# Two graph layers in one pass over the adjacency matrix: row scaling two tiles later, separate semaphores for the late low parts

## The chip, the cores and the metric

The kernel runs on one core of one Trainium2 chip. The metric is the time of one execution on the device in microseconds (us). A profiled execution also has a span, from its first to its last instruction. The engines are named as the profile names them: PE (matrix engine; PEld its weight loads), DVE (vector engine), ACT (scalar engine), POOL (GpSimd), SP (the queue that issues the tile loads). POOL also issues DMAs, in order with its own instructions.

## The reference

`adj` is 8192 x 8192 in fp32, `x` is 8192 x 128; both layers use the same `adj`.

```python
def layer0(x, adj, W, b):
    neigh = adj @ x
    return x @ W[:, :128].T + neigh @ W[:, 128:].T + b

def layer1(H, A, W, b):
    A_t = A + eye(n)
    D = A_t.sum(axis=1)
    D_inv = where(D > 0, D ** -0.5, 0)
    HW = H @ W.T + b
    return relu((D_inv[:, None] * A_t * D_inv[None, :]) @ HW)

x = layernorm(x + layer0(x, adj, W0, b0))
x = layernorm(x + layer1(x, adj, W1, b1))
```

## The kernel before, in words

The matrix is cut into 16 x 16 tiles of 512 x 512 (1 MB each). Each of the 416 steps of `STEPS` loads one tile into one of four buffers (`raw`, by SP, L185), and splits it: ACT rounds it to the high part `a_hi` (L214), DVE subtracts to get the low part `a_lo` (L337). Both parts have two buffers. PE multiplies the high part with the high and low part of a weight (L572, 8 matmuls of 512 columns), then the low part with the high weight (L578, 4 matmuls).

A step's kind says which weight: F uses `z` (x projected for layer 0), D uses `z` and `g` (the scaled rows of layer 1) on the same tile and so takes PE twice as long, L and X use `g` alone. Block row `row` of layer 0 is done at step `END0[row]`: 15, 31, 47, 63, then every 20, 24 and 28 steps, the last, row 15, at 350. From row 4 on, D and L steps are mixed in; behind the end of rows 4 to 7 eight F steps follow, behind rows 8 to 10 one L and eight F, behind rows 11 to 14 one L and four F. What follows counts steps from a row's end as +1, +2 and so on.

After a row's end: PE adds x's own part (L586) and turns the row (L594); ACT copies it; at +3 DVE measures it (`measure`, L350 to L356) and POOL computes the powers (`powers`, L453 to L463: a sum, `pow_out`, then three small steps, the last giving `g_scale`). At +5 DVE multiplies the row with `g_scale` (`scale_g`, L360) into `wide`; at +6 ACT rounds that to `g_hi` (L239) and DVE takes the rest `g_lo` (L366); at +7 DVE normalises the row to `x1` (`normalise`, L373, four instructions), POOL stores x1 to DRAM (L471) and loads the next block of x^T into `wide` (L475). Every engine runs its part of a step in program order; DVE first takes the low part of a step and then what hangs on it:

```python
for row in ended0(t - 5):
    scale_g(row)
for row in ended0(t - 6):
    rest_of_g(row)
for row in ended0(t - 7):
    normalise(row)
```

Layer 1's row sums need all `g`, so they are gathered in parts. The D steps of a row (sums `own`) and the 24 groups of four L steps (sums `late`, groups 0 to 23) are "low parts" that are stored in DRAM (`low_spill`): ACT or DVE copies a sum out of PSUM (`copy_own`; `copy_late`, L377 to L381, which waits until the group before has landed, since there is one copy buffer), POOL stores it (`store_own`, `store_late`, L486, adding in DRAM). The last X steps, 352 to 415, add columns 12 to 15 to each row. `last_steps` gives their order by hand for rows 0 to 2.

While row 15 runs, the room of `z` becomes free slice by slice, and POOL loads x1 (`x1_back_in`, L491) and the low parts (`low_back_in`, L499) into it. `held` lists the step of row 15 that uses slice `col` last. Low parts 3, 7 and 11 (`full`) wait for late groups 21, 22 and 23, and by their first argument for `END0[NB - 1]`, the end of row 15. All these loads count on one semaphore, `s_back`.

For each row of the last steps DVE adds the low part (`add_low`, L389), PE projects (L608), ACT takes the relu (L249), DVE adds x1 (`residual`, L400) and measures (L402), POOL computes powers (L506 to L516), ACT normalises (L257), POOL stores. `add_low(0)` waits for all 31 loads on `s_back`; the later rows then need no such wait.

Of the kernel before, what the change touches and what calls it, by code (L numbers as in the profile page):

```python
# [39 lines left out]
def last_steps():  # L40

    c = NB - SB
    head = [(0, c), (0, c + 1), (0, c + 2), (1, c), (1, c + 1), (1, c + 2), (0, c + 3), (2, c), (1, c + 3),
            (2, c + 1), (2, c + 2), (2, c + 3)]
    return [("X", *at) for at in head + [(i, j) for i in range(3, NB) for j in range(c, NB)]]


# [6 lines left out]

LATE = [t for t, (kind, _, _) in enumerate(STEPS) if kind == "L"]
GROUPS = [LATE[n:n + SB] for n in range(0, len(LATE), SB)]
DIAGONAL = [t for t, (kind, i, j) in enumerate(STEPS) if kind in "LX" and i == j]


def two_layers(nc, tiles, x_t, w0_t, w1_t, b0, b1, eye, out):  # L60
# [6 lines left out]

    def ended0(t):
        return [row for row in range(NB) if END0[row] == t]

    def owned(t):
        return [row for row in OWN if OWN[row] == t]
# [8 lines left out]
    with ctx:  # L81
# [6 lines left out]
        def sem(name):  # L88
            return ctx.enter_context(nc.semaphore(name))
# [69 lines left out]
        s_x1, s_x1st = sem("x1_ready"), sem("x1_stored")  # L159
        s_own, s_ownst = sem("own_low_copied"), sem("own_low_stored")  # L160
        s_sum, s_latest = sem("late_low_copied"), sem("late_low_stored")
        s_back, s_x1last = sem("x1_and_low_back"), sem("last_x1_moved")
        s_acc, s_pj, s_relu = sem("row_sum_ready"), sem("row_projected"), sem("relu_ready")
        s_res, s_stat2, s_rstd2 = sem("residual_added"), sem("last_stats_ready"), sem("last_powers_ready")
        s_y = sem("y_ready")
# [33 lines left out]
        @block.scalar  # L199
        def _(act):  # L200
            def round_z(j):
                act.wait_ge(s_zp, j + 1)
                nc.scalar.activation(z_hi[:, j, :, 0:LAST], ps_z[j % len(ps_z)][:, :, 0:LAST], ACT.Copy
                                     ).then_inc(s_zh, 1)

            def round_tile(t):
                n = t % RAW
                act.wait_ge(s_raw[n], 16 * (t // RAW + 1))
                if t in DIAGONAL:
                    act.wait_ge(s_diag, DIAGONAL.index(t) + 1)  # L210
                if t >= 2:
                    act.wait_ge(s_hifree, t - 1)
                    act.wait_ge(s_lo, t - 1)
                nc.scalar.activation(a_hi[:, t % 2, :, :],  # L214
                                     raw[:, n * TILE:(n + 1) * TILE].rearrange("p (c m) -> p c m", c=KC),
                                     ACT.Copy).then_inc(s_hi, 1)

            def copy_row(row):
                act.wait_ge(s_row, row + 1)
                nc.scalar.activation(acc_t[:, :], acc[row % 2][:, :], ACT.Identity, bias=b0_col[:, 0:1]  # L220
                                     ).then_inc(s_oa, 1)

            def copy_own(row):
                act.wait_ge(s_lofree, OWN[row] + 1)
                if row == SB:
                    act.wait_ge(s_w1, 1)
                else:
                    act.wait_ge(s_ownst, 16 * (row - SB))
                nc.scalar.activation(low_own[:, :], own[:, :], ACT.Copy).then_inc(s_own, 1)

            def fetch_h(row):
                act.wait_ge(s_tr, row + 1)
                if row > 0:
                    act.wait_ge(s_x1, row)
                nc.scalar.activation(h_v[:, :, 0:LAST], tr_v[:, :, 0:LAST], ACT.Copy).then_inc(s_h, 1)

            def round_g(row):
                act.wait_ge(s_gr, row + 1)
                nc.scalar.activation(g_hi[:, row, :, :], g_raw, ACT.Copy).then_inc(s_gh, 1)  # L239

            def relu(row):
                act.wait_ge(s_pj, row + 1)
                if row == 0:
                    act.wait_ge(s_latest, 16 * len(GROUPS))
                else:
                    act.wait_ge(s_res, row)
                for c in range(KC):
                    k = row * KC + c
                    done = nc.scalar.activation(relu_v[:, c, :], ps_out[row % 2][:, c, :], ACT.Relu,  # L249
                                                scale=dinv[:, k:k + 1])  # L250
                done.then_inc(s_relu, 1)

            def finish(row):
                act.wait_ge(s_rstd2, row + 1)
                n = row % 3
                for c in range(KC):
                    done = nc.scalar.activation(h2[n][:, c, :], h2[n][:, c, :], ACT.Identity,  # L257
                                                bias=shift2[:, n, c:c + 1], scale=rstd2[:, n, c:c + 1])
                done.then_inc(s_y, 1)

            for j in range(AHEAD):
                round_z(j)
            for t in range(COUNT + 9):
                if t < COUNT:
                    round_tile(t)
                if 2 <= t and t + 1 < NB:
                    round_z(t + 1)
                for row in ended0(t - 2):
                    copy_row(row)
                for row in owned(t - 2):  # L270
                    copy_own(row)
                for row in ended0(t - 3):
                    fetch_h(row)
                for row in ended1(t - 3):
                    relu(row)
                for row in ended0(t - 6):
                    round_g(row)
                for row in ended1(t - 8):
                    finish(row)

        @block.vector
        def _(dve):
# [100 lines left out]
            def add_low(row):  # L383
                dve.wait_ge(s_lofree, END1[row] + 1)
                if row == 0:
                    dve.wait_ge(s_back, 16 * (2 * NB - 1))
                if row >= 2:
                    dve.wait_ge(s_pj, row - 1)
                nc.vector.tensor_tensor(sum_t[row % 2][:, :], last_sum[row % 3][:, :], low_back[:, row, :], ALU.add  # L389
                                        ).then_inc(s_acc, 1)  # L390

            def residual(row):
                dve.wait_ge(s_relu, row + 1)
                if row >= 3:
                    dve.wait_ge(s_yst[row % 3], 16 * (row // 3))
                elif row == 2:
                    dve.wait_ge(s_ownst, 16 * (NB - SB))
                elif row == 1:
                    dve.wait_ge(s_x1last, 16)
                nc.vector.tensor_tensor(h2[row % 3], relu_v, x1_back[:, row, :, :], ALU.add).then_inc(s_res, 1)  # L400

            def measure_last(row):  # L402
# [5 lines left out]
            for t in range(COUNT + 5):  # L408
# [19 lines left out]
                    residual(row)  # L428
                for row in ended1(t - 4):
                    measure_last(row)  # L430
                for row in ended0(t - 5):
                    scale_g(row)
                for row in ended0(t - 6):
                    rest_of_g(row)
                for row in ended0(t - 7):
                    normalise(row)

        @block.gpsimd
        def _(pool):
# [48 lines left out]
            def x1_back_in(t, col):  # L488
                pool.wait_ge(s_lofree, t + 1)
                pool.wait_ge(s_x1st, 16 * (col + 1))  # L490
                pool.dma_start(x1_back[:, col, :, :].rearrange("p c f -> p (c f)"), x1_spill[col, :, :]  # L491
                               ).then_inc(s_back, 16)

            def low_back_in(t, col, groups):
                pool.wait_ge(s_lofree, t + 1)
                pool.wait_ge(s_latest, 16 * groups)
                if col >= SB:
                    pool.wait_ge(s_ownst, 16 * (col - SB + 1))
                pool.dma_start(low_back[:, col, :], low_spill[col, :, :]).then_inc(s_back, 16)  # L499

            def move_last_x1():
                pool.wait_ge(s_x1, NB)
# [18 lines left out]
                pool.dma_start(out_v[row, :, :, :], h2[row % 3]).then_inc(s_yst[row % 3], 16)  # L521

            held = [(t, col) for t, (kind, row, col) in enumerate(STEPS) if row == NB - 1 and kind in "FD"]
            full = {SB * u + SB - 1: len(GROUPS) - NB // SB + 2 + u for u in range(NB // SB - 1)}
            for t in range(COUNT + 9):
                if t == NB + 1:
# [4 lines left out]
                    store_late(n)  # L531
                for row in ended0(t - 3):
                    powers(row)
                for row in ended0(t - 7):
                    store_x1(row)
                    if row + 1 < NB:
                        load_xt(row + 1)
                    else:
                        move_last_x1()
                for at, col in held:  # L540
                    if t == max(at + 2, END0[NB - 2] + 9) and col < NB - 1:
                        x1_back_in(at, col)
                        if col not in full:
                            low_back_in(at, col, len(GROUPS) - NB // SB + 1)
                for col in full:
                    if t == GROUPS[full[col] - 1][-1] + 4:
                        low_back_in(END0[NB - 1], col, full[col])
                if t == END0[NB - 1] + 3:
                    low_back_in(END0[NB - 1], NB - 1, len(GROUPS))
                for row in ended1(t - 4):  # L550
                    powers_last(row)
                for row in ended1(t - 8):
# [159 lines left out]
```

## Time and profile before

| | us |
|---|---|
| median of three runs | 1512.6 |
| lowest, highest | 1511.38, 1515.75 |
| the profiled execution's own time | 1517.12 |
| its span | 1515.3 |
| PE busy | 1465.7 |
| DVE busy | 1072.7 |
| ACT busy | 878.3 |
| POOL busy | 258.7 |

The profile is of one execution. Its span is 1.8 us shorter than that execution's time. PE's busy time comes from modelled ends of pipelined matmuls, so a busy PE can still be one that is slower than it could be; the distance between the starts of its steps tells that better. The clock row gives the granted share of PE's 2.4 GHz.

### The profile page before, as it was taken

The page shows a single profiled execution, that of the slowest core. Times are in us where ns is not written, and L with a number is a line of the kernel's source. Part 1 is how long each engine was busy: PE and PEld are TensorE (multiplying, and loading weights), DVE is VectorE, ACT ScalarE, POOL GpSimd, SP SyncE. Part 2 cuts the span into 40 slices and gives each one's busy share as a digit, 9 for nine tenths or more (in the row PEclk, how much of TensorE's full clock was granted, in tenths as well). Part 3 has the DMA queues.
Part 4 walks back from the last instruction along what each step waited for, and adds up shares of the span by engine and source line. Part 5 has one row for each costly group of instructions (what it writes and reads, how often), then busy time and mean ns, then how long its engine had stood idle before and what let it go on. Part 6 is the DMA issues. An engine that isn't in the chain of part 4 may idle for free.

```text
span 1515.3 us, 16468 instructions
## 1 busy us (share of the span) xinstructions
PE 1465.7 (97%) x6498; PEld 1198.1 (79%) x6498; DVE 1072.7 (71%) x906; ACT 878.3 (58%) x621; POOL 258.7 (17%) x269
## 2 busy tenths in 40 slices
PE   7999999999999999999999999999999999789997
PEld 6887787787878787887878888888888888678885
DVE  5888887768676757567575765756755756589997
ACT  5676665656565546455464544544544544478886
POOL 0012210202020202010020200200200300456454
PEclk9999999999999999999999999999999999899999
DMA  9999998888888878888797787887877897989995
GB/s 358 331 378 359 356 386 323 307 325 325 319 330 300 334 264 300 293 268 332 260 327 264 275 301 265 286 296 264 291 276 275 291 383 253 326 328 380 377 363 196
DMA packets 73629, 472.16 MB, mean 312 GB/s; under 512 B 8928, under 2 KB 9568, under 8 KB 20304
## 3 DMA queue, kind: packets, MB, share of 16 engines
q1 hardware_dynamic: 62880, 440.76, 78.4%
q0 software_dynamic: 10672, 30.35, 6.3%
q8 instruction: 51, 0.84, 0.2%
q14 instruction: 26, 0.21, 0.0%
HBM read 452.99 MB, written 17.83 MB: 311 GB/s over the span
## 4 chain that ended last, share of the span: by engine, by line
PE 71%; issue 11%; DVE 7%; POOL 5%; DMA 3%; ACT 2%; SPq 0%; ACTq 0%; DVEq 0%; POOLq 0%
PE acc L572 24%; PE acc L578 12%; PE own L572 12%; PE late L572 10%; PE own L578 6%; PE late L578 5%; DVE a_lo L337 4%; POOL pow_out L457 3%; ACT a_hi L214 2%; POOL pow_in L455 2%; DMA low_spill<-raw 1%; PE late L608 1%; PE acc L586 1%; DVE stats L343 1%; DVE x L373 1%
## 5 line engine op out<-in xcount | busy, mean ns | idle before, releaser
L337 DVE TENSOR_TENSOR a_lo<-raw,a_hi 128x2048 fp32r<-128x2048 f32 x416 | 948.4, 2288 | 371.2 <-ACT a_hi L214 369.6
L214 ACT ACTIVATE a_hi<-raw 128x2048 fp32r<-128x2048 f32 x416 | 796.2, 1917 | 563.8 <-PE own L572 240.0
L572 PE MATMUL acc<-a_hi,z_lo 128*128 128x512 f32 x1024 | 406.0, 397 | 2.6 <-ACT a_hi L214 2.6
L572 PE MATMUL acc<-a_hi,z_hi 128*128 128x512 f32 x1024 | 400.0, 391 | 0.0
L578 PE MATMUL acc<-a_lo,z_hi 128*128 128x512 f32 x1024 | 279.4, 395 | 16.5 <-DVE a_lo L337 16.5
L578 PEld LDWEIGHTS acc<-a_lo,z_hi 128*128 128x128 f32 x1024 | 189.3, 188 | 67.9 <-DVE a_lo L337 30.3
L572 PEld LDWEIGHTS acc<-a_hi,z_lo 128*128 128x128 f32 x1024 | 192.8, 188 | 44.6 <-issue 4.8
L572 PEld LDWEIGHTS acc<-a_hi,z_hi 128*128 128x128 f32 x1024 | 192.9, 188 | 41.5 <-issue 1.9
L572 PE MATMUL own<-a_hi,g_lo 128*128 128x512 f32 x464 | 182.7, 394 | 0.0
L572 PE MATMUL own<-a_hi,g_hi 128*128 128x512 f32 x464 | 182.5, 393 | 0.0
L572 PE MATMUL late<-a_hi,g_lo 128*128 128x512 f32 x384 | 152.8, 398 | 0.0
L572 PE MATMUL late<-a_hi,g_hi 128*128 128x512 f32 x384 | 149.6, 389 | 0.0
L578 PE MATMUL own<-a_lo,g_hi 128*128 128x512 f32 x464 | 124.8, 391 | 1.6 <-DVE a_lo L337 1.6
L578 PEld LDWEIGHTS own<-a_lo,g_hi 128*128 128x128 f32 x464 | 87.6, 189 | 20.8 <-DVE a_lo L337 2.5
L578 PE MATMUL late<-a_lo,g_hi 128*128 128x512 f32 x384 | 102.7, 389 | 0.0
L572 PEld LDWEIGHTS own<-a_hi,g_lo 128*128 128x128 f32 x464 | 88.1, 190 | 18.3
L572 PEld LDWEIGHTS own<-a_hi,g_hi 128*128 128x128 f32 x464 | 88.1, 190 | 18.3
L572 PEld LDWEIGHTS late<-a_hi,g_lo 128*128 128x128 f32 x384 | 72.1, 188 | 16.8 <-issue 1.9
L572 PEld LDWEIGHTS late<-a_hi,g_hi 128*128 128x128 f32 x384 | 72.1, 188 | 16.7 <-issue 1.9
L578 PEld LDWEIGHTS late<-a_lo,g_hi 128*128 128x128 f32 x384 | 72.1, 188 | 15.1
L486 POOL DMA_DIRECT2D low_spill<-raw x20 | 17.7, 883 | 387.0 <-DVE raw L381 387.0
L572 PE MATMUL acc<-a_hi,g_lo 128*128 128x512 f32 x176 | 69.5, 395 | 0.0
(104 smaller groups left out, 814.5 us busy)
## 6 DMA issues: line engine op xcount, KB each, us to landing
raw<-tiles SPq DMA_DIRECT2D x416, 1024.0 KB, 5.7
low_spill<-raw POOLq DMA_DIRECT2D x24, 256.0 KB, 5.8
wide<-x_t POOLq DMA_DIRECT2D x16, 256.0 KB, 4.5
x_spill<-x POOLq DMA_DIRECT2D x16, 256.0 KB, 4.5
z_lo<-low_spill POOLq DMA_DIRECT2D x16, 256.0 KB, 8.6
z_hi<-x_spill POOLq DMA_DIRECT2D x15, 256.0 KB, 8.2
low_spill<-low_own POOLq DMA_DIRECT2D x12, 256.0 KB, 6.0
out<-h POOLq DMA_DIRECT2D x5, 256.0 KB, 6.1
```

Source lines behind the costliest of these rows:

```text
L214: nc.scalar.activation(a_hi[:, t % 2, :, :], raw[:, n * TILE:(n + 1) * TILE].rearrange("p (c m) -> p c m", c=KC), ACT.Copy).then_inc(s_hi, 1)
L337: nc.vector.tensor_tensor(a_lo[:, t % 2, :, :], raw[:, n * TILE:(n + 1) * TILE].rearrange("p (c m) -> p c m", c=KC), a_hi[:, t % 2, :, :]. ...
L343: done = nc.vector.bn_stats(stats[:, c, :], from_h[:, c, :])
L373: done = nc.vector.tensor_scalar(x1_v[:, c, :], h_v[:, c, :], mean_var[:, c, 0:1], pow_out[:, c:c + 1], ALU.subtract, ALU.mult)
L455: nc.gpsimd.tensor_tensor(pow_in[:, 0:KC], mean_var[:, :, 1], eps[:, :], ALU.add).then_inc(s_pool, 1)
L457: nc.gpsimd.tensor_tensor(pow_out[:, :], pow_in[:, :], minus_half[:, :], ALU.pow).then_inc(s_pool, 1)
L486: pool.dma_start(low_spill[row, :, :], low_late, accum_op=ALU.add).then_inc(s_latest, 16)
L572: done = nc.tensor.matmul(bank[:, :], part[:, c, :], a_hi[:, t % 2, c, :], start=first and c == 0 and part is lo, stop=False)
L578: done = nc.tensor.matmul(bank[:, :], hi[:, c, :], a_lo[:, t % 2, c, :], start=False, stop=final and c == KC - 1)
L586: nc.tensor.matmul(acc[row % 2][:, :], ws_t[:, :], wide[:, :], start=False, stop=True).then_inc(s_row, 1)
L608: done = nc.tensor.matmul(ps_out[row % 2][:, c, :], sum_t[row % 2][:, c * P:(c + 1) * P], w1c[:, :], start=True, stop=True)
```

## The change

`SCALE` moves `scale_g`, ACT's `round_g`, `rest_of_g`, `normalise`, `store_x1` and `load_xt` two steps later (one step in row 15). The order of the steps of rows 0 to 2 in the last part changes, so that `X 0,15` is step 359 (before 358) and `X 1,15` step 361 (before 360). `s_back` is split: x1 on `s_x1back`, which `residual(0)` waits for; the 12 early low parts on `s_lowback`, for `add_low(0)`; low parts 3, 7, 11 on one semaphore each and 15 on another, for their own rows. The loads of low parts 3, 7 and 11 wait for their own slice's last use instead of the end of row 15, and are issued one step later behind their group; so is that of 15.

```diff
-    head = [(0, c), (0, c + 1), (0, c + 2), (1, c), (1, c + 1), (1, c + 2), (0, c + 3), (2, c), (1, c + 3),
-            (2, c + 1), (2, c + 2), (2, c + 3)]
+    head = [(0, c), (0, c + 1), (0, c + 2), (1, c), (1, c + 1), (1, c + 2), (2, c), (0, c + 3), (2, c + 1),
+            (1, c + 3), (2, c + 2), (2, c + 3)]
...
+SCALE = [7] * (NB - 1) + [6]
...
+    def scaled(t):
+        return [row for row in range(NB) if END0[row] + SCALE[row] == t]
...
-                for row in ended0(t - 6):
+                for row in scaled(t - 1):
                     round_g(row)
...
                 if row == 0:
-                    dve.wait_ge(s_back, 16 * (2 * NB - 1))
+                    dve.wait_ge(s_lowback, 16 * (NB - NB // SB))
+                elif row == NB - 1:
+                    dve.wait_ge(s_lowlast, 16)
+                elif row % SB == SB - 1:
+                    dve.wait_ge(s_lowfull[row // SB], 16)
...
                 elif row == 1:
                     dve.wait_ge(s_x1last, 16)
+                else:
+                    dve.wait_ge(s_x1back, 16 * (NB - 1))
...
-                for row in ended0(t - 5):
+                for row in scaled(t):
                     scale_g(row)
-                for row in ended0(t - 6):
+                for row in scaled(t - 1):
                     rest_of_g(row)
-                for row in ended0(t - 7):
+                for row in scaled(t - 2):
                     normalise(row)
...
-            def low_back_in(t, col, groups):
+            def low_back_in(t, col, groups, signal):
                 pool.wait_ge(s_lofree, t + 1)
                 pool.wait_ge(s_latest, 16 * groups)
                 if col >= SB:
                     pool.wait_ge(s_ownst, 16 * (col - SB + 1))
-                pool.dma_start(low_back[:, col, :], low_spill[col, :, :]).then_inc(s_back, 16)
+                pool.dma_start(low_back[:, col, :], low_spill[col, :, :]).then_inc(signal, 16)
...
+            held_by = {col: t for t, col in held}
...
-                for row in ended0(t - 7):
+                for row in scaled(t - 2):
                     store_x1(row)
...
-                            low_back_in(at, col, len(GROUPS) - NB // SB + 1)
+                            low_back_in(at, col, len(GROUPS) - NB // SB + 1, s_lowback)
                 for col in full:
-                    if t == GROUPS[full[col] - 1][-1] + 4:
-                        low_back_in(END0[NB - 1], col, full[col])
-                if t == END0[NB - 1] + 3:
-                    low_back_in(END0[NB - 1], NB - 1, len(GROUPS))
+                    if t == GROUPS[full[col] - 1][-1] + 5:
+                        low_back_in(held_by[col], col, full[col], s_lowfull[col // SB])
+                if t == END0[NB - 1] + 4:
+                    low_back_in(END0[NB - 1], NB - 1, len(GROUPS), s_lowlast)
```

## Rows read from the trace of the kernel before

**Rows 1.** The page: PE's busy time; the granted clock in 40 slices.

```profile
PE 1465.7 (97%) x6498; PEld 1198.1 (79%) x6498; DVE 1072.7 (71%) x906; ACT 878.3 (58%) x621; POOL 258.7 (17%) x269
...
PEclk9999999999999999999999999999999999899999
```

**Rows 2.** The waits: who waited for whom, us in total, times, longest.

```profile
DVE wide L360 <- POOL g_scale L463: 34.7, 16, 2.5
...
PE acc L578 <- DVE a_lo L337: 24.7, 21, 8.2
```

**Rows 3.** Timeline of PE, end of row 1: start, us, [idle before <- releaser].

```profile
129.00 1.07 PE L578 MATMUL acc<-a_lo,z_hi 128*128 128x512 f32 x4
131.72 1.07 PE L578 MATMUL acc<-a_lo,z_hi 128*128 128x512 f32 x4
135.98 1.20 PE L578 MATMUL acc<-a_lo,z_hi 128*128 128x512 f32 x4 [1.38 <-DVE a_lo L337]
...
142.01 1.20 PE L578 MATMUL acc<-a_lo,z_hi 128*128 128x512 f32 x4 [0.20 <-DVE a_lo L337]
144.89 1.07 PE L578 MATMUL acc<-a_lo,z_hi 128*128 128x512 f32 x4
```

**Rows 4.** Timeline of DVE, then of POOL, in the same stretch.

```profile
124.91 0.86 DVE L343 BATCH_NORM_STATS2 stats<-h 128x6 f32<-128x128 f32 x4
...
126.11 4.67 DVE L337 TENSOR_TENSOR a_lo<-raw,a_hi 128x2048 fp32r<-128x2048 f32 x2
133.04 0.69 DVE L360 TENSOR_TENSOR wide<-h,g_scale 128x508 f32<-128x508 f32 x1 [2.26 <-POOL g_scale L463]
...
138.65 1.11 DVE L373 TENSOR_SCALAR x<-h,mean_var,pow_out 128x128 f32<-128x128 f32 x4
139.68 6.69 DVE L337 TENSOR_TENSOR a_lo<-raw,a_hi 128x2048 fp32r<-128x2048 f32 x3
...
128.50 3.81 POOL L457 TENSOR_TENSOR pow_out<-pow_in,minus_half 128x8 f32<-128x8 f32 x1
```

**Rows 5.** Timeline of PE, end of row 8.

```profile
590.30 1.07 PE L578 MATMUL acc<-a_lo,z_hi 128*128 128x512 f32 x4
...
603.68 1.07 PE L578 MATMUL acc<-a_lo,z_hi 128*128 128x512 f32 x4
```

**Rows 6.** Timeline of POOL and of DVE, end of row 15.

```profile
1291.56 0.55 POOL L499 DMA_DIRECT2D z_lo<-low_spill  x1 [56.01 <-PE own L578]
...
1294.80 0.93 POOL L486 DMA_DIRECT2D low_spill<-raw  x1
...
1306.59 0.69 DVE L381 COPY raw<-late 128x512 f32<-128x512 f32 x1 [8.28 <-DMA low_spill<-raw]
```

**Rows 7.** Timeline of PE, steps 353 to 369.

```profile
1299.73 1.07 PE L578 MATMUL acc<-a_lo,g_hi 128*128 128x512 f32 x4
1310.84 2.08 PE L578 MATMUL acc<-a_lo,g_hi 128*128 128x512 f32 x4 [8.22 <-DVE a_lo L337]
...
1332.68 1.16 PE L608 MATMUL late<-w1c,acc_t 128*128 128x128 f32 x8 [3.68 <-DVE acc_t L389]
...
1340.75 1.05 PE L608 MATMUL late<-w1c,wide 128*128 128x128 f32 x8
...
1364.95 1.07 PE L578 MATMUL own<-a_lo,g_hi 128*128 128x512 f32 x4
```

**Rows 8.** Windows: length, busy by engine; the last three: PE clock, DMA share, GB/s.

```profile
1306.55:1316.79 10.24, 5.95 (x14) 4.70 (x15) 7.63 (x15) 2.46 (x3) 8.25 (x13) 0.50 0.81 255
1333.86:1337.27 3.41, 3.41 (x9) 2.68 (x9) 3.17 (x2) 1.20 (x5) 0.00 (x0) 0.50 0.44 161
```

**Rows 9.** Timeline of POOL: powers of row 15; a small product among the last steps.

```profile
1313.12 1.67 POOL L457 TENSOR_TENSOR pow_out<-pow_in,minus_half 128x8 f32<-128x8 f32 x1
...
1374.22 4.26 POOL L516 TENSOR_TENSOR shift<-shift,rstd 128x4 f32<-128x4 f32 x1
```

**Rows 10.** Windows, columns as in rows 8: a stretch of single steps in row 2.

```profile
146.00:168.00 22.00, 22.00 (x96) 17.83 (x95) 17.99 (x9) 15.27 (x10) 0.00 (x0) 1.00 1.01 404
```

More of the change, by code:

```diff
@@ L161, in two_layers @@
         s_sum, s_latest = sem("late_low_copied"), sem("late_low_stored")
-        s_back, s_x1last = sem("x1_and_low_back"), sem("last_x1_moved")
+        s_x1back, s_x1last = sem("x1_back"), sem("last_x1_moved")
+        s_lowback, s_lowlast = sem("low_back"), sem("last_low_back")
+        s_lowfull = [sem(f"full_low{u}_back") for u in range(NB // SB - 1)]
         s_acc, s_pj, s_relu = sem("row_sum_ready"), sem("row_projected"), sem("relu_ready")
@@ L491, in x1_back_in @@
                 pool.dma_start(x1_back[:, col, :, :].rearrange("p c f -> p (c f)"), x1_spill[col, :, :]
-                               ).then_inc(s_back, 16)
-            def low_back_in(t, col, groups):
+                               ).then_inc(s_x1back, 16)
+            def low_back_in(t, col, groups, signal):
                 pool.wait_ge(s_lofree, t + 1)
```

## The prediction

> **What bounds the kernel now.** I read the page first. The matrix engine PE is busy for 97% of the span, so only the rest and the steps that PE makes slower than it could can be won, and its clock is full but for one slice near the end [rows 1]. Then the waits, longest in total: what stops PE is nearly all one thing, DVE being late with the low part of a tile (`a_lo`), 24.7 us in 21 stops, the longest 8.2 us; the row beside it shows DVE waiting 34.7 us, 16 times, for POOL's `g_scale` [rows 2]. Then PE's step starts (the x4 low matmuls) at the end of block row 1. A single step takes 2.72 us (129.00 to 131.72); from 131.72 to 144.89 four steps take 13.17 us in place of 10.88, 2.29 us lost, in a stop of 1.38 us and one of 0.20 [rows 3]. Then DVE and POOL beside it: DVE finishes two low parts at 130.78 and waits 2.26 us for `g_scale`, to 133.04 [rows 4]; from there on it has no time in hand, so that the four normalisations two steps later make PE stop again. Block rows 1 to 7 repeat this. In rows 8 to 10 four steps take 13.38 us, 2.50 lost [rows 5]. The count closes: 24.7 less 8.2 is 16.5 us in the other 20 stops, two at each of ten row ends, 1.65 us for a pair; the one shown has 1.58. So the ends of rows 0 and 11 to 14 hardly stop PE (after 11 to 14 double steps follow), and I count nothing there.
>
> The 8.2 us belong to the start of the last steps. POOL's load of low part 3 waits 56.01 us, to 1291.56, for the end of row 15; the store of late group 22 stands behind it and is issued at 1294.80; DVE's copy of group 23, which needs that store's landing, waits 8.28 us, to 1306.59 [rows 6]. PE then stops for 8.22 us, and later 3.68 us more, for row 0's sum, which comes late too because DVE waits for a low part that was loaded last [rows 7]. Behind both stops the clock reads 0.50, for 10.24 and 3.41 us, 1.2 in place of 2.4 GHz [rows 8].
>
> **Part 1, the scaling two steps later.** Nothing is removed: per block row one product with `g_scale` (0.69 us), the rest of g (as wide, taken at the same), four normalisations (1.11 together), ACT's rounding of g, one store and one load by POOL move from steps +5, +6, +7 after the row's end to +7, +8, +9 (+6, +7, +8 in row 15). In row 1 `g_scale` was there at 133.0 [rows 4]. Without the wait, the low parts of +6 and +7 end at 133.50 and 136.22 (2.72 each from 130.78), the second 3.2 us after `g_scale`. The wait is gone; what is late next is DVE's own work. At +5 the low part ended 0.94 us before PE took it [rows 3, 4]: that much is in hand. Low parts back to back take 2.23 us (6.69 for three), so DVE regains 0.49 per step. Neighbours overlap by 0.08 (133.04 to 138.65 holds two low parts, the product and the rest). The product costs 0.61: 0.82 left; the rest 0.61: 0.70 left; the normalisations 1.03: 0.16 left, and then it recovers. So PE need not stop, and all 2.29 us (2.50 in rows 8 to 10) come back: 7 x 2.29 + 3 x 2.50 = 23.5 us. ACT's rounding runs beside the low part of +8. `s_g` comes two steps later; its first users are at +13 or more (row 11), but in row 15 at +9, where g is done at +7; nobody waits. POOL's store of x1 and load of x's next block come two steps (5 to 8 us) later, for users 7 or more steps away; at the end of row 14 the batch of x1 and low loads queued behind that store moves with it, over 100 us ahead of its use. All these cost nothing on the path.
>
> Not shown before: how long POOL's chain takes when DVE doesn't stand still for it. The nearest rows: `pow_out` took 3.81 us begun beside a low part, 1.67 with none; a small product 4.26 us where low parts ran back to back [rows 4, 9]. Lower end: the chain is as now, no cost. Upper end: it is held until DVE reaches the product and stops, then needs 1.67 + 0.7 for its three small steps, 2.4 us, and the old stop is back two steps later. I take 0.2 us per boundary, 2 us in all: between low parts DVE pauses for up to 0.49 us in these steps (2.72 less 2.23), as a rule enough, I judge, for POOL to begin. The Trainium skill (SBUF — State Buffer, Who interferes with whom) speaks against the change here: a VectorE instruction with two inputs in SBUF and a GpSimd instruction that reads SBUF exclude each other for a whole instruction. By that rule alone the sum would lie at the upper end, some 1490; the 4.26 us agrees with it, and whether a pause of 0.49 us is enough no row here shows.
>
> A second cost: DMA. In full stretches of single steps the DMA engines are at a share of 1.01 with 404 GB/s [rows 10]; one 1.05 MB tile per 2.72 us is 385, and the moved store and load add half a tile per row. The lost 2.29 us gave that time so far. At 404 GB/s 16.5 tiles take 42.8 us, a row of 16 steps without stops at least 43.5. It fits, with little to spare; I take 0.3 us for each of rows 1 to 3, 0.9. Part 1: 23.5 - 2.0 - 0.9 = 20.6 us.
>
> **Part 2, low parts, order of the last steps.** Loads 3 and 7 now wait for their own slice's step and for their late group; that store was issued three steps earlier, and behind them stand loads for the same steps and the next group's store. Should POOL wait there for some us, group 22's store still goes out 8 steps, half of them double, some 30 us ahead of DVE's copy of group 23, against 11.8 us from issue to copy in the crowded case (1294.80 to 1306.59) [rows 6]. The copy's 8.28 us go. Row 0's sum now waits for the 12 loads not held up, and comes a step later; the 3.68 us go. The extra semaphores cost waits that are long met, nothing.
>
> What is late next is DVE again. From its free time, 1306.59 - 8.28 = 1298.31 [rows 6], to the end of the low part of step 369 it has 16 low parts x 2.23 = 35.7 us; seven tile-wide adds, the copy, the product and the rest, 10 x 0.61 = 6.1; statistics of row 15 and three of finished rows at 1.2 (124.91 to 126.11 [rows 4]), 4.8; normalise 1.0. Sum 47.6: 1345.9. PE from 1299.73: 16 x 2.72 = 43.5 and four projections of at most 1.05, 4.2 [rows 7]: 1347.4. Now step 369's low matmuls start at 1364.95 [rows 7]: 17.6 us less. The two sums are near each other and row 15's chain has but three steps, so I take off 0.8 us: 16.8. (Of the loss, half the half-clock time, 6.8 us, is no wait, but follows from the stops.) Lower bound: DVE's work unevenly placed, up to 3 us more lost. Above: nothing, PE is at its step time.
>
> **Sum.** 20.6 + 16.8 = 37.4. Span 1515.3 to 1477.9; the profiled execution 1517.1 to 1479.7. It stands 4.5 us above the median of 1512.6, so the median would be 1475.2: I say 1475.
>
> **Rivals.**
> - The wait only moves (part 1's upper end). For: rows 9. Against: the pauses between low parts. Part 1 then brings 0 to 8 us, and the head 1.5 less: 1490 at 5 us.
> - DMA becomes the bound of single steps. For: the share of 1.01. Against: the rates above. 1 to 3 us per row in rows 1 to 3 and at the head: 1475 + 7 = 1482.
> - Part 2 does not do what it says: the head meets another wait of the same length (late group's landing, DVE's crowded steps). Half of its 16.8 stays: 1483; all: 1492.
> - Slower: PE's clock. Twenty stops like those of 1.38 and 0.20 us left it at full; 3.68 and 8.22 us were followed by half clock [rows 1, 3, 7, 8]. If DVE's wait at +7 made PE stop as long as the shorter of these two and the half clock lasted as after the longer, each boundary would cost 3.7 + 5.1 (half of 10.24) in place of 2.35, 6.4 more; ten of them 64, less 16.8: 1560. It needs `g_scale` 4.6 us (3.7 and the 0.9 in hand) behind DVE; but POOL needs only 2.4 us once DVE stands still, so I hold it very unlikely.
>
> **Chances.** Forecast 0.68, wait moves 0.13, DMA 0.10, head 0.07, slower 0.02. The forecast's own range is 1470 to 1480. The range 1468 to 1488 takes in DMA and half of the head's loss, and the mild forms of the moved wait; below, costs taken but not incurred (3.7 us) and the spread of the runs. A measurement can tell about 0.3%, 4.5 us. All cases but the last lie more than 20 us below 1512.6; only the upper ends of two together come near no change: faster 0.95, same 0.03, slower 0.02.
>
> **What would show it.** Right: DVE's wait for `g_scale` near zero but for row 15; no PE stop at +6 to +10 of rows 1 to 10, step starts 2.72 us apart there; DVE's copy of group 23 without wait, no POOL wait of 56 us, clock 1.00 at the head. Wrong: DVE waiting over 1 us at the product of most rows (the moved wait); ACT, and PE after it, waiting for tile loads in rows 1 to 3 (DMA); a PE stop of several us among steps 354 to 369 (head); a half clock outside the end (slower).

## The result, and the profile after

| | before | after |
|---|---|---|
| median of 4 runs, us | 1511.99 | 1489.44 |
| lowest to highest | 1509.51 to 1515.75 | 1487.96 to 1499.77 |
| the profiled execution | 1517.12 | 1488.27 |
| its span | 1515.3 | 1486.5 |

The ratio is 0.9858, 95% interval 0.9832 to 0.9885: faster by some 22.5 us. The forecast was 1475 with a range of 1468 to 1488, so the direction was right, and the time came out 14.4 us above the forecast and 1.4 above its range.

The page of the kernel after, busy us of each engine, answers to [rows 1]:

```profile
PE 1458.8 (98%) x6498; PEld 1196.4 (80%) x6498; DVE 1074.6 (72%) x906; ACT 879.9 (59%) x621; POOL 270.1 (18%) x269
```

Its waits (who waits <- for whom: us in total, times, longest) answer to [rows 2]:

```profile
ACT a_hi L221 <- DMA raw<-tiles: 49.1, 48, 2.2
...
DVE h L413 <- DMA out<-h: 5.7, 1, 5.7
...
PE acc L592 <- DVE a_lo L344: 1.4, 7, 0.2
DVE wide L367 <- POOL g_scale L476: 0.5, 1, 0.5
```

What the change aimed at is gone: DVE's 34.7 us for `g_scale` are 0.5, PE's 24.7 for `a_lo` at the sum `acc` 1.4; at the sum `own` PE's wait rose from 1.6 to 6.3, most of it one new stop, shown below. PE is busy for 6.9 us less, in a span that is 28.8 shorter. Two waits for DMAs are larger or new: ACT's for tile loads was 22.2 us in 22 stops before, and DVE's for the store of a finished row (`out<-h`) wasn't there.

To see where the time went, I take from PE's timeline the end of each step's x4 low matmuls, and call what lies between two ends beyond 2.72 us (5.44 for a D step) the loss of that step. Projections and row ends cost some of it in every kernel; the differences count.

| loss in steps, us | 1 to 63 | 64 to 353 | 354 to 369 | 370 to 384 | 385 to 415 |
|---|---|---|---|---|---|
| before | 21.4 | 38.5 | 21.7 | 2.7 | 9.1 |
| after | 21.6 | 19.6 | 5.9 | 9.1 | 9.2 |

The differences sum to 28.0 us, and the first step ends 0.9 earlier (it ends anywhere from 18.2 to 19.8 us in the traces of the two kernels): the 28.8 us between the spans. The second column gave 18.9, 18.5 of it at the ends of rows 3 to 10 (steps 64 to 238); the start of the last steps gave 15.8. The first column gave nothing: the ends of rows 1 and 2 (steps 32 to 63) lose 7.1 us in place of 7.6, steps 16 to 31 lose 0.7 more. Steps 370 to 384 took 6.4 back.

**Ends of rows 3 to 10.** The timeline of the kernel after at the end of row 3 (start, us, [idle before <- releaser]): PE's low matmuls, DVE, POOL.

```profile
225.64 1.07 PE L592 MATMUL acc<-a_lo,z_hi 128*128 128x512 f32 x4
228.36 1.07 PE L592 MATMUL acc<-a_lo,z_hi 128*128 128x512 f32 x4
231.08 1.07 PE L592 MATMUL acc<-a_lo,z_hi 128*128 128x512 f32 x4
233.80 1.09 PE L592 MATMUL acc<-a_lo,z_hi 128*128 128x512 f32 x4
...
220.02 4.67 DVE L344 TENSOR_TENSOR a_lo<-raw,a_hi 128x2048 fp32r<-128x2048 f32 x2
225.12 2.29 DVE L344 TENSOR_TENSOR a_lo<-raw,a_hi 128x2048 fp32r<-128x2048 f32 x1 [0.42 <-ACT a_hi L221]
227.84 2.29 DVE L344 TENSOR_TENSOR a_lo<-raw,a_hi 128x2048 fp32r<-128x2048 f32 x1 [0.43 <-ACT a_hi L221]
230.05 0.68 DVE L367 TENSOR_TENSOR wide<-h,g_scale 128x508 f32<-128x508 f32 x1
...
222.42 3.82 POOL L470 TENSOR_TENSOR pow_out<-pow_in,minus_half 128x8 f32<-128x8 f32 x1
...
227.68 0.19 POOL L476 TENSOR_TENSOR g_scale<-pow_out,dinv 128x4 f32<-128x4 f32 x1
```

Where [rows 3] had 4.26 us between two starts, there are 2.72 throughout. `pow_out` is as slow as before (3.82 us), but `g_scale` is ready at 227.87, 2.2 us before DVE wants it at 230.05.

**The start of the last steps.** The timeline of DVE in the kernel after, group 23, answers to [rows 6]:

```profile
1278.66 0.68 DVE L388 COPY raw<-late 128x512 f32<-128x512 f32 x1
```

The 8.28 us ahead of this copy are gone, and so are PE's stops of 8.22 and 3.68 us [rows 7]; none of its stops at `acc` is longer than 0.2 us.

**The new stop, step 371.** The timeline of POOL, ACT, DVE and PE in the kernel after:

```profile
1323.36 0.20 POOL L529 TENSOR_TENSOR shift<-shift,rstd 128x4 f32<-128x4 f32 x1
1323.69 2.16 POOL L522 TENSOR_TENSOR pow_in<-mean_var,eps 128x4 f32<-128x4 f32 x1
...
1327.16 1.49 POOL L529 TENSOR_TENSOR shift<-shift,rstd 128x4 f32<-128x4 f32 x1
1328.59 0.81 POOL L534 DMA_DIRECT2D out<-h  x1
...
1318.73 1.63 ACT L264 ACTIVATE h<-h,shift,rstd 128x128 f32<-128x128 f32 x4
...
1336.89 0.69 DVE L413 TENSOR_TENSOR h<-raw,z_hi 128x512 f32<-128x512 f32 x1 [5.68 <-DMA out<-h]
...
1339.83 2.08 PE L592 MATMUL own<-a_lo,g_hi 128*128 128x512 f32 x4 [4.63 <-DVE a_lo L344]
```

ACT finishes y of row 0 at 1320.36. POOL issues its store only at 1328.59, after the powers of row 2, and it lands 8.2 us later. Row 3's sum (L413) goes into the same buffer, so DVE stands still for 5.68 us, with the next low part behind it, and PE stops for 4.63. Its low matmuls then take 2.08 in place of 1.07 us: from 1339.43 to 1342.84 the granted clock is 0.50, 1.2 GHz, as behind the stops in [rows 8]. The windows view, columns as there:

```profile
1339.43:1342.84 3.41, 3.01 (x7) 2.43 (x8) 3.38 (x10) 1.91 (x1) 1.78 (x1) 0.50 0.55 192
```

### The profile page after: what moved, and what is told of

Read it like the earlier page. It is cut to its first block, busy times and chain, and to the rows that moved or that the text cites. A ratio compares the mean times of both kernels' runs of the same rounds, so it can differ in the third digit from the quotient of the medians.

```text
span 1486.5 us, 16469 instructions
## 1 busy us (share of the span) xinstructions
PE 1458.8 (98%) x6498; PEld 1196.4 (80%) x6498; DVE 1074.6 (72%) x906; ACT 879.9 (59%) x621; POOL 270.1 (18%) x269
## 4 chain that ended last, share of the span: by engine, by line
PE 85%; DVE 5%; DMA 5%; ACT 2%; issue 2%; POOL 0%; SPq 0%; ACTq 0%; DVEq 0%
PE acc L586 30%; PE acc L592 15%; PE own L586 13%; PE late L586 12%; PE own L592 7%; PE late L592 6%; DMA raw<-tiles 4%; DVE a_lo L344 4%; ACT a_hi L221 2%; PE acc L600 1%; PE late L622 1%; DVE stats L350 1%; DMA out<-h 1%; PE late L579 0%; DMA x<-x_t 0%
```

## The experiments

The loss of each in the same steps, and its median against the runs of the kernel before beside it (a time without an interval is of one run):

| | 1 to 63 | 64 to 353 | 354 to 369 | 370 to 384 | 385 to 415 | us | ratio [95%] |
|---|---|---|---|---|---|---|---|
| e1 before, again | 21.5 | 38.2 | 18.9 | 3.6 | 11.0 | 1516.99 | |
| e2 after, again | 22.4 | 21.1 | 6.1 | 8.4 | 9.2 | 1491.87 | 0.9859 [0.9830, 0.9888] |
| e3 store first | 21.8 | 19.3 | 6.1 | 3.3 | 12.7 | 1486.47 | 0.9829 [0.9800, 0.9858] |
| e4 old order | 23.7 | 20.2 | 5.6 | 3.9 | 12.6 | 1488.09 | 0.9827 [0.9794, 0.9860] |
| e5 half loads | 16.8 | 20.8 | 6.9 | 7.8 | 9.0 | 1483.64 | |
| e6 scaling back | 22.5 | 34.9 | 9.1 | 7.5 | 9.1 | 1509.85 | 0.9975 [0.9957, 0.9994] |
| e7 scaling alone | 20.2 | 19.5 | 19.8 | 2.7 | 9.0 | 1497.01 | 0.9898 [0.9878, 0.9918] |
| e8 store by ACT | 20.4 | 20.1 | 5.7 | 9.0 | 12.8 | 1492.46 | 0.9859 [0.9837, 0.9882] |
| e9 pause alone | 20.7 | 26.0 | 19.9 | 2.7 | 10.1 | 1502.71 | 0.9915 [0.9884, 0.9947] |
| e10 pause, store first | 22.1 | 26.0 | 6.9 | 4.1 | 11.6 | 1492.56 | 0.9853 [0.9822, 0.9883] |
| e11 store first, again | 22.7 | 20.2 | 5.9 | 3.6 | 12.7 | 1487.63 | 0.9818 [0.9782, 0.9854] |

### e1, e2: both kernels again

> The kernel before, unchanged, for a second profile. The profiled execution on record stood 4.5 us above the median of its runs. If that distance belongs to the crowded start of the last steps (POOL's burst of loads, the late group's store), this profile's steps 354 to 369 will differ from the first (21.7 us over step time) by several us and the row ends (2.3 us each in rows 1 to 7) will not. If it belongs to the tile loads, rows 1 to 3 will differ and the last steps will not.

> The changed kernel, unchanged, beside the others on one chip: 1486 to 1491 us. The theory (DVE's add of x1 for row 3 waits for the landing of row 0's result, whose store stands in POOL's queue behind row 2's powers) expects the wait of 5.7 us and the stop of PE at step 371 again in this profile, within 1 us. If the stop was an accident of one execution's DMA, it is gone or under 2 us.

The stop at step 371 is there again (8.4 us in steps 370 to 384), and steps 64 to 353 lose 21.1 us, near the 19.6 of the first trace. e1 has the row ends of the first trace of before, and 2.8 us less at the start of the last steps. So neither the loss nor the gain was of one execution.

### e3, e11: the store ahead of the next powers

```diff
-                for row in ended1(t - 4):
-                    powers_last(row)
                 for row in ended1(t - 8):
                     if row < NB - 1:
                         store_y(row)
+                for row in ended1(t - 4):
+                    powers_last(row)
```

> POOL issues a row's result store ahead of the powers of a later row in the same step. Theory (queue order): row 0's store goes out when row 1's powers are done, about 5 us earlier; it lands 8 us later, about when DVE comes to row 3's add: the wait of 5.7 us falls to under 1 us, PE's stop at step 371 from 5.8 us to under 1.5, the time falls by 4 to 6 us against the changed kernel. Rival (DMA is too full for the store to land in time, whenever it is issued): the landing takes 12 us or more, the wait stays above 3 us, the time falls by under 2 us. Second rival (POOL's powers are now late behind the stores): new waits for the powers among the last steps, no gain.

> The kernel after with the store of y ahead of the next powers, once more beside the two runs above on one chip. As measured before, 1484 to 1489; no wait of DVE for a store of y, no stop of PE at step 371. If that first result was luck of the run, it comes out with the kernel after, 1489 to 1493, and the stop's 5 us are found in other steps.

The timeline of e3, POOL and DVE:

```profile
1323.18 0.20 POOL L529 TENSOR_TENSOR shift<-shift,rstd 128x4 f32<-128x4 f32 x1
1323.40 0.81 POOL L534 DMA_DIRECT2D out<-h  x1
1324.24 1.43 POOL L522 TENSOR_TENSOR pow_in<-mean_var,eps 128x4 f32<-128x4 f32 x1
...
1330.53 0.68 DVE L413 TENSOR_TENSOR h<-raw,z_hi 128x512 f32<-128x512 f32 x1
```

The DMA issues of e3 and, second, of the kernel after at that place (KB, us from issue to landing):

```profile
out<-h POOLq DMA_DIRECT2D x1, 256.0 KB, 4.7
```

```profile
out<-h POOLq DMA_DIRECT2D x1, 256.0 KB, 8.2
```

The store goes out 5.2 us earlier and has landed when DVE wants the buffer. The stop is gone in both runs (3.3 and 3.6 us in steps 370 to 384), and the median is 5.4 us under e2's on the same chip. Some of it is given back later: steps 385 to 415 lose 3.5 us more, where ACT and DVE now wait 5.3 and 5.1 us for tiles (none and 1.2 in the kernel after). By its median this is the fastest of the versions that load all tiles, but its interval overlaps those of the kernel after and of e4: that the stop is gone is shown, the rank isn't.

### e4: the old order of the last steps

```diff
-    head = [(0, c), (0, c + 1), (0, c + 2), (1, c), (1, c + 1), (1, c + 2), (2, c), (0, c + 3), (2, c + 1),
-            (1, c + 3), (2, c + 2), (2, c + 3)]
+    head = [(0, c), (0, c + 1), (0, c + 2), (1, c), (1, c + 1), (1, c + 2), (0, c + 3), (2, c), (1, c + 3),
+            (2, c + 1), (2, c + 2), (2, c + 3)]
```

> The changed kernel with the order of the last steps as before, so that row 0 ends at step 358 and row 1 at 360. Theory (queue order): row 0's store is a step earlier in POOL's order, ahead of row 2's powers: the wait for its landing is under 1 us and the stop at step 371 gone, 4 to 6 us less than the changed kernel, unless the old order itself costs something at steps 358 to 360 (row 15's g is ready one step before its first use): up to 1 us back. Rival (DMA too full): the stop stays.

With row 0 finished a step earlier, POOL's list has its store ahead of row 2's powers, at 1324.61, and the stop is gone too. The start of the last steps is no slower for it (5.6 us against 5.9). So it was the new order that put the store behind the powers; nothing in these runs shows the order to be worth anything here.

### e5: half of each tile in steps 20 to 63

```diff
+                width = TILE // 2 if 20 <= t < 64 else TILE
-                sp.dma_start(raw[:, n * TILE:(n + 1) * TILE], tiles[row * NB + col, :, :]).then_inc(s_raw[n], 16)
+                sp.dma_start(raw[:, n * TILE:n * TILE + width], tiles[row * NB + col, :, 0:width]).then_inc(s_raw[n], 16)
```

It leaves out the loading of the second half of those 44 tiles; the steps compute on what the buffer held.

> The changed kernel; the tile loads of steps 20 to 63 (rows 1 to 3) bring only half of each tile, the other half of the buffer keeps an earlier tile, so what is computed differs; every instruction on DVE, ACT and PE stays. Theory (tile loads land late in rows 1 to 3): ACT's waits for tile loads there go, and with them PE's stops at +8, +10, +13 and +14 of rows 1 and 2; their loss of 2.4 and 2.3 us falls to under 0.4 each, the time by 4 to 5 us. Rival (DVE's own work at +7 to +9 does not fit into its step time): the stops at +8 and +10 stay at 0.2 and 0.5 us or more, the time falls by under 2 us.

The windows view of the kernel after, columns as in [rows 8]:

```profile
146.00:168.00 22.00, 21.69 (x91) 16.52 (x91) 16.87 (x8) 14.69 (x9) 0.00 (x0) 1.00 0.96 375
```

The waits of e5:

```profile
ACT a_hi L222 <- DMA raw<-tiles: 18.0, 18, 2.5
```

Steps 1 to 63 lose 16.8 us in place of 21.6, 4.8 less, and ACT's wait for tiles falls from 49.1 to 18.0, none of that in these steps. Of the 4.8 us, 4.3 lie in steps 32 to 63: behind the ends of rows 1 and 2 the loads have taken the place of POOL's chain. How much they take varies. In the seven traces with the scaling two steps later and all tiles loaded (after, e2, e3, e4, e7, e8, e11) steps 32 to 63 lose 4.2 to 9.3 us, 6.9 on average; in the six of the kernel before 7.3 to 9.5, 8.0 on average; in e5 2.8. The kernel before was not run with half loads.

In the stretch of [rows 10] the kernel after moves 375 GB/s at a share of 0.96, not the 404 at 1.01 of before, though ACT waits for tiles there. The two stretches don't hold the same transfers. The DMA view of it, before and then after (queue: packets, MB, share of 16 engines; q1 is SP's, q0 POOL's):

```profile
q1 hardware_dynamic: 1228, 8.89, 100.9%
```

```profile
q1 hardware_dynamic: 1056, 7.73, 90.3%
q0 software_dynamic: 160, 0.52, 6.0%
```

The moved store of x1 and load of x now fall into this stretch, 0.52 MB, which was tiles alone before. The two queues together still move less, 8.25 MB in place of 8.89; why, no run here shows.

### e6, e7: each part alone

e6 is the kernel after with `SCALE = [5] * NB`; e7 is the kernel before with `SCALE` and the lines that use it.

> The changed kernel with the scaling at +5 for all rows as before, so part 2 and the new order alone. Theory by the two profiles (row ends bring 19.4 us, the last steps 9.4 net of the new stop): stops of 2.3 to 2.6 us at the ends of rows 1 to 10 again, a span some 19 us longer than the changed kernel's, 1508 to 1513 us. Rival (the gain of the row ends is smaller in most executions than in the profiled one): under 14 us longer, below 1506.

> The kernel before with the scaling two steps later (one in row 15), old order, old semaphores: part 1 alone. Theory by the two profiles: row ends as in the changed kernel, the crowded start of the last steps as before (PE stops of some 8 and 4 us there), no stop at step 371; 19 us below the kernel before, 1493 to 1496 us, 2 to 6 us above the changed kernel. Rival (part 2 brings as much as the 15.8 us of the first steps in the profile, in all executions): 1500 us or more.

Part 1 alone brings 16.3 us of median, part 2 with the new order 3.4 (1513.29 beside both). Steps 64 to 353 of e6 lose 34.9 us in place of the 38.5 of before: at rows 4 and 6 of its trace `pow_out` took 1.67 us, and DVE waited only 0.50 us for `g_scale`. In e6's trace the start of the last steps loses 9.1 us, 8 to 13 less than in six traces of the kernel before (17.2 to 21.7), and steps 370 to 384 lose 7.5, 4.8 more than before. Part 2 does what it says, and the stop of its new order takes 4.8 us of it back.

### e8: ACT issues the stores of y

```diff
                 done.then_inc(s_y, 1)
+                if row < NB - 1:
+                    act.wait_ge(s_y, row + 1)
+                    act.dma_start(out_v[row, :, :, :], h2[n]).then_inc(s_yst[n], 16)
```

> The changed kernel with the result stores of rows 0 to 14 issued by ACT right behind the instruction that makes them, in place of POOL. Theory (queue order): row 0's store goes out some 8 us earlier than in the changed kernel, lands before DVE needs the buffer, no stop at step 371, and POOL is freed of 0.8 us per row: as the kernel with the stores first or up to 2 us less, 1483 to 1487 us. Rival (ACT's wait for its own result and the issue delay its rounding of the next tile): PE stops of 0.3 us or more per row appear in the last steps, 1488 us or more.

The timeline of e8, ACT and DVE (ACTq is ACT's sequencer, issuing a DMA):

```profile
1320.69 0.43 ACTq L269 DMA_DIRECT2D out<-h  x1
...
1336.00 0.69 DVE L416 TENSOR_TENSOR h<-raw,z_hi 128x512 f32<-128x512 f32 x1 [3.81 <-DMA out<-h]
```

The DMA view of e8 from 1318 to 1345 us: two queues (packets, MB, share of 16 engines; q1 is SP's, q10 ACT's) and the issue of that store:

```profile
q1 hardware_dynamic: 1066, 7.78, 79.7%
q10 hardware_dynamic: 1584, 0.79, 9.8%
...
out<-h ACTq DMA_DIRECT2D x1, 256.0 KB, 15.2
```

A miss. The store is issued 7.9 us earlier than in the kernel after, but takes 15.2 us in place of 8.2, and DVE still waits 3.81. The queue's packets are small: 0.79 MB in 1584 of them, 0.5 KB each, beside tile loads of 7.3 KB a packet (7.78 MB in 1066). The Trainium skill (DMA: Bandwidth & Descriptors, Queues, rings and completion order) says that a DMA engine takes turns between its queues packet by packet; small packets could then get a small share while tiles are loading. But the DMA view of all of e8 speaks against that as the whole cause (the second line: median us to landing of five of the stores):

```profile
q10 hardware_dynamic: 7920, 3.93, 0.9%
out<-h ACTq DMA_DIRECT2D x5, 256.0 KB, 7.8
```

All 15 stores go in packets of 0.5 KB. The first two take 15.2 and 14.2 us, at a DMA share of 0.98 (1318 to 1335 us); the eleven after them 4.7 to 9.3, beside tile loads too, at a share of 0.92 (1345 to 1475). Why the first two take so long stays open.

### e9, e10: a pause of DVE for POOL

```diff
+                for row in ended0(t - 5):
+                    dve.wait_ge(s_stat, row + 1)
+                    for c in range(2):
+                        nc.vector.bn_stats(stats[:, c, :], h_v[:, c, :])
                 if t < COUNT:
                     rest_of_tile(t)
```

e9 adds this to the kernel before; e10 adds it to e6, with the store first.

> The kernel before, with nothing of the change: two of DVE's small statistics (0.2 us each, their result is not used) stand ahead of the low part of step +5, so that DVE leaves off its two-input subtraction for 0.4 us just when POOL wants to begin pow_out. Theory, the port: POOL's pow_out begins 0.0 to 0.2 us after DVE's low part has begun and can't go on until that low part ends, 2.1 to 2.3 us of its 3.6 to 3.8; begun in a pause it takes 1.7. Then pow_out takes 1.7 us at nearly every row, DVE's wait for g_scale falls from 2.3 us to about 0.5, PE's loss at the ends of rows 1 to 10 from 2.3 to 2.7 us to about 0.6, and the time falls by 15 to 18 us, to 1495 to 1499, as much as the two steps did alone. Rival, POOL's chain is as long as it is, whatever DVE does: pow_out stays at 3.6 to 3.8, the stops stay or grow by 0.4 us each, 1513 to 1517.

> The kernel after with the scaling back at +5, +6, +7 in all rows, the pause of the run before this one ahead of the low part of +5, and the store of y ahead of the next powers in POOL's queue. If what the two later steps bring is only that DVE no longer stands still for POOL's blocked chain, this gives the same as the kernel after with the store first, 1484 to 1490, a little more for the stops of about 0.5 us that the pause leaves. Rival, the later steps also spread DVE's work so that PE keeps its pace: then it stays 5 to 10 us above, 1492 to 1497.

The timeline of e9, DVE and POOL, at the end of row 1; it answers to [rows 4]:

```profile
128.82 0.48 DVE L412 BATCH_NORM_STATS2 stats<-h 128x6 f32<-128x128 f32 x2
129.21 2.27 DVE L337 TENSOR_TENSOR a_lo<-raw,a_hi 128x2048 fp32r<-128x2048 f32 x1
131.99 0.69 DVE L360 TENSOR_TENSOR wide<-h,g_scale 128x508 f32<-128x508 f32 x1 [0.50 <-POOL g_scale L467]
...
129.04 1.67 POOL L461 TENSOR_TENSOR pow_out<-pow_in,minus_half 128x8 f32<-128x8 f32 x1
130.79 0.76 POOL L464 TENSOR_TENSOR dinv<-pow_out,deg_pos 128x4 f32<-128x4 f32 x1
```

The groups of e9 (busy us, mean ns | idle us before):

```profile
L461 POOL TENSOR_TENSOR pow_out<-pow_in,minus_half 128x8 f32<-128x8 f32 x16 | 26.8, 1672 | 1.3
```

Begun in the pause, `pow_out` takes 1.67 us at all 16 rows, where it took 3.6 to 3.83 in rows 1 to 14 before, and DVE waits 0.50 us in place of 2.26. Two unused instructions of 0.2 us bring 13.5 us (1516.22 to 1502.71), a little less than expected: `dinv`, begun under the next low part, is held until that ends, and a row end still loses 0.7 us (1.1 to 1.3 in rows 8 to 10). The rival, a chain that is slow by itself, falls. e10 stays 4.9 us above e11, and its trace has the difference in this rest: steps 64 to 353 lose 26.0 us in place of 20.2. So the two later steps are worth more than the pause.

### e12 to e15: four more traces of the kernel before

> The kernel before, unchanged; one more trace of it. If its spread comes from the race at the ends of rows 2, 4 and 6: its time lies 1.7 us under 1517 for each of these rows whose pow_out takes 1.7 us in place of 3.8, and nothing else differs by more than 1 us. Rival, the start of the last steps: pow_out at 3.8 in these rows whatever the time, and PE's loss from step 354 to 369 (21.7 and 18.9 us in the two traces) carries the difference. Rival, tile loads: the difference lies in the steps where ACT waits for a tile.

> The same as the look before it: 1.7 us less for each of rows 2, 4 and 6 whose pow_out takes 1.7 us, or the difference in steps 354 to 369, or where ACT waits for tiles.

> The same as the looks before it: 1.7 us less for each of rows 2, 4 and 6 whose pow_out takes 1.7 us, or the difference in steps 354 to 369, or where ACT waits for tiles.

> The same as the looks before it: 1.7 us less for each of rows 2, 4 and 6 whose pow_out takes 1.7 us, or the difference in steps 354 to 369, or where ACT waits for tiles.

| | 1 to 63 | 64 to 353 | 354 to 369 | 370 to 384 | 385 to 415 | us |
|---|---|---|---|---|---|---|
| e12 | 24.5 | 37.0 | 17.2 | 2.7 | 13.6 | 1517.43 |
| e13 | 23.8 | 38.4 | 20.7 | 2.7 | 12.4 | 1521.29 |
| e14 | 23.2 | 38.4 | 17.3 | 2.7 | 10.6 | 1514.58 |
| e15 | 22.9 | 38.6 | 17.4 | 2.7 | 9.7 | 1513.66 |

The timeline of DVE in e15: its copy of group 23, held 8.28 us in [rows 6].

```profile
1304.05 0.69 DVE L381 COPY raw<-late 128x512 f32<-128x512 f32 x1 [5.54 <-DMA low_spill<-raw]
```

The theory of the race was that `pow_out` now and then begins ahead of the low part and then takes 1.7 us. It does (rows 1, 5 and 8 of e12, rows 2 and 14 of e15), but this doesn't carry the spread: steps 64 to 353 lose the same in all but one trace, e12, with 1.5 us less. What varies is the start of the last steps (17.2 to 21.7 us) and the waits for tiles at both ends of the kernel. The execution that I read had the longest start of six; the five others average 18.3, 3.4 less.

## Why the forecast missed

**The sum against the trace.** The saving of 37.4 us came out as 28.8 between the two profiled executions: the first two columns gave 1.9 less than the 20.6, the head 1.0 less than the 16.8, steps 370 to 384 took 6.4, and the rest is small (0.9 more before the first step, 0.2 less at the end).

**Part 1, gross: right.** Rows 3 to 10 gave 18.5 us; by the forecast's terms 5 x 2.29 + 3 x 2.50 = 18.95.

**Part 1, POOL's chain: 2.0 taken, 0 measured.** The worry was real, as e9 shows: a small POOL instruction that begins under a low part is held until that low part ends. The Trainium skill (SBUF — State Buffer, Who interferes with whom) states this lock for a whole instruction, and e9 agrees: `dinv`, begun at 130.79, ends at 131.55, the low part at 131.48. But the upper end that I worked out from it, POOL held until DVE stops of its own, did not come. The timeline of DVE and POOL at the end of row 15 of the kernel after, where three low parts run back to back:

```profile
1280.60 6.79 DVE L344 TENSOR_TENSOR a_lo<-raw,a_hi 128x2048 fp32r<-128x2048 f32 x3
...
1282.99 3.60 POOL L470 TENSOR_TENSOR pow_out<-pow_in,minus_half 128x8 f32<-128x8 f32 x1
1286.67 0.78 POOL L473 TENSOR_TENSOR dinv<-pow_out,deg_pos 128x4 f32<-128x4 f32 x1
```

POOL gets in between the second and the third. The second ends at about 1285.1 (two thirds of 6.79), and `pow_out` 1.5 us later: a wait of 2.1 us, of one low part, and then its own work. POOL isn't always let in. The 4.26 us of [rows 9], in the kernel before, lie under these instructions of DVE:

```profile
1373.34 4.49 DVE L337 TENSOR_TENSOR a_lo<-raw,a_hi 128x2048 fp32r<-128x2048 f32 x2
1377.74 0.69 DVE L400 TENSOR_TENSOR x<-raw,z_hi 128x512 f32<-128x512 f32 x1
```

A product of 0.2 us, begun under the first low part, was held through the second and the sum, and ended at 1378.48, with the sum (1378.43); the kernel after has two such products, of 4.26 and 4.27 us, among its last steps. What decides it no run here shows. At the row ends the two steps left room: from its first sum to `g_scale` POOL's chain took 7.7 us at rows 3 to 7, in place of 6.7 before, and `g_scale` was ready 2.2 to 2.5 us before DVE's product in rows 2 to 14. In row 1 the chain took 10.4 us, and nothing was left in hand. So the wait didn't move, and the 0 is less safe than it looks.

**Part 1, DMA: 0.9 taken, 4.8 measured.** One step that failed is "it fits, with little to spare", which held the stretch's 404 GB/s against the demand as if that rate were assured. The sum counted the moved store and load over a whole row, while that rate was read in a stretch without them. With POOL's chain out of the way the loads became the next limit in rows 1 and 2: of the 4.6 us expected from these two, 0.4 came, steps 16 to 31 lost 0.7 more than before (they lose 2.0 to 4.0 in the traces of before), and e5 gives back 4.8. The rival with 1 to 3 us per row was right in size for these rows.

**Part 2, the waits: right, the size in part by luck.** POOL's load of low part 3 no longer waits 56 us for row 15, DVE's copy goes without a wait, and the 15.8 us of the head are near the 16.8. But the base was an execution with a long head (e12 to e15): against the other five traces the same end would have been 12.4 better, 18.3 less 5.9. In medians part 2 alone brought 3.4, net of its new stop of 4.8 us (e6).

**Part 2, the order: the term that was missing.** The forecast said that row 0's sum "comes a step later", and left it there. Its store then falls into the iteration of POOL's list in which row 2's powers are issued first: 5 us of POOL's chain ahead of a store whose buffer row 3 needs. This is the other step that failed: 6.4 us in the trace, put at nothing; e3 and e4 remove them in two ways. The rule that I had followed for x1's store, to look at every queue that a moved step is moved past, was not applied to y's.

**From the profile to the median.** The forecast took off 4.5 us for how the profiled execution of before stood to its median. After, the profiled execution lies 1.2 below its median, so 5.7 us lie here, beside the 8.6 between the savings of 37.4 and 28.8; the two make up the distance from the sum's 1475.2. The long head of the execution read explains up to 3.4 of them; the rest stays open, since traces of the faster executions (1505 us was seen) are not among the six.

**Rivals not met.** Between the first 19 us and the last 8, PE's clock fell once, for 3.4 us behind the new stop, and nowhere at the row ends.

## What to carry to other kernels

When a step is moved by one, write out the lists of all queues for the iterations around it, the finished rows' stores too: an in-order queue that computes and issues DMAs can put 5 us of arithmetic ahead of a store that frees a buffer. A wait that ends first hides the next limit; a DMA share of 1.01 before is a warning that the time won in that stretch may go to the loads. Read the terms of a sum from two or three executions where the kernel's spread is near the size of a term.

## What was not expected of the hardware

A pause of 0.4 us in DVE's two-input work more than halves a small POOL instruction (3.8 to 1.67 us). Between low parts that run back to back POOL was let in at some boundaries (1285.1) and held over another (4.26 us in [rows 9]). A 256 KB store took 4.7 and 8.2 us through POOL's queue and 15.2 through ACT's at the same place in the kernel, but ACT's later ones 4.7 to 9.3. The DMA engines moved 375 GB/s where they had moved 404, with the compute waiting for them and POOL's two moved transfers among the tiles.
